# A decoder layer on one core: loads with long rows, the context first, a new order of issue, and three products of zeros at TensorE's start

**Trace summary.** One profiled execution on the slowest core, in us unless ns is written; L12 is line 12 of the kernel. 1 busy time (PEld: TensorE's weight loads), 2 busy tenths in 40 slices (PEclk: granted clock), 3 DMA queues, 4 the chain that ended last, 5 costly groups with the idle time before them and its releaser, 6 DMA issues.

```text
span 502.9 us, 8312 instructions
## 1 busy us (share of the span) xinstructions
PE 464.4 (92%) x2960; PEld 310.7 (62%) x2960; DVE 370.9 (74%) x789; ACT 283.0 (56%) x563; POOL 173.2 (34%) x178
## 2 busy tenths in 40 slices
PE   2979999889999999999999999999999999999593
PEld 2544765647775775658675777558675775585371
DVE  3755899987578957599588958896688976875433
ACT  4575787657663765547654565547653665444020
POOL 1221145357434334224333433342242433423211
PEclk9999999999999999999999999999999999999787
DMA  8950201002702100020100400120000200000000
GB/s 231 358 178 7 80 1 42 2 2 57 216 2 61 46 1 1 0 83 4 42 1 22 104 2 2 42 64 1 1 2 0 65 1 1 23 1 6 17 21 21
DMA packets 12154, 22.74 MB, mean 45 GB/s; under 512 B 2129, under 2 KB 2513, under 8 KB 11985
## 3 DMA queue, kind: packets, MB, share of 16 engines
q1 hardware_dynamic: 12112, 22.21, 14.5%
HBM read 20.11 MB, written 2.10 MB: 44 GB/s over the span
## 4 chain that ended last, share of the span: by engine, by line
PE 78%; DVE 11%; ACT 5%; issue 3%; POOL 2%; DMA 1%; SPq 0%; POOLq 0%; ACTq 0%; DVEq 0%
PE bank L514 45%; PE bank L522 17%; PE bank L694 5%; PE bank L659 4%; PE bank L600 3%; PE bank L594 1%; PE bank L666 1%; PE bank L617 1%; DMA cw<-in_wq 1%; DVE x L955 1%; ACT ekt L1070 1%; DVE cs L802 1%; DVE eq L930 1%; ACT eqt L1070 1%; DVE norms L807 1%
## 5 line engine op out<-in xcount | busy, mean ns | idle before, releaser
L1336 POOL TENSOR_TENSOR eq<-eq,qrec 128x512 f32<-128x512 f32 x64 | 70.6, 1102 | 149.2 <-DVE qrec L939 149.1
L1070 ACT ACTIVATE ekt<-bank 128x512 f32<-128x512 f32 x64 | 38.2, 596 | 43.3 <-PE bank L659 21.6
L925 DVE TENSOR_REDUCE qmax<-bank 128x8 f32<-128x512 f32 x64 | 43.5, 679 | 23.4 <-PE bank L514 23.1
L514 PE MATMUL bank<-down_sb,cw 128*128 128x512 f32 x128 | 59.7, 594 | 0.0
L1070 ACT ACTIVATE eqt<-bank 128x512 f32<-128x512 f32 x64 | 38.2, 596 | 36.9 <-PE bank L522 33.6
L1173 ACT ACTIVATE ek<-bank,kneg 128x512 f32<-128x512 f32 x64 | 43.9, 686 | 26.2 <-DVE kneg L911 25.8
L911 DVE TENSOR_REDUCE kneg<-bank 128x1 f32<-128x512 f32 x64 | 43.6, 681 | 20.1 <-PE bank L514 19.7
L935 DVE TENSOR_REDUCE qsum<-eq 128x8 f32<-128x512 f32 x64 | 43.3, 676 | 13.2 <-ACT eq L1191 12.7
L930 DVE TENSOR_TENSOR eq<-bank,qmax 128x512 f32<-128x512 f32 x64 | 43.8, 684 | 11.4 <-PE bank L522 10.8
L1329 POOL TENSOR_TENSOR prob<-prob,srec 128x512 f32<-128x512 f32 x32 | 33.5, 1049 | 52.5 <-DVE srec L889 52.5
L1191 ACT ACTIVATE eq<-eq 128x512 f32<-128x512 f32 x64 | 40.1, 628 | 18.9 <-DVE eq L930 18.4
(11 more groups left out here) (132 smaller groups left out, 1072.6 us busy)
## 6 DMA issues: line engine op xcount, KB each, us to landing
c<-in_ctx SPq DMA_DIRECT2D x16, 256.0 KB, 5.0
xt_in<-in_xt SPq DMA_DIRECT2D x8, 256.0 KB, 2.5
ct<-in_ctx_t SPq DMA_DIRECT2D x8, 256.0 KB, 3.0
x<-in_x SPq DMA_DIRECT2D x8, 256.0 KB, 4.7
down_sb<-in_up_w SPq DMA_DIRECT2D x4, 512.0 KB, 8.5
down_sb<-in_down_w SPq DMA_DIRECT2D x1, 2048.0 KB, 10.7
out<-cw SPq DMA_DIRECT2D x8, 256.0 KB, 2.0
cw<-in_wq SPq DMA_DIRECT2D x4, 272.0 KB, 4.2
```

Source lines behind the costliest of these rows:

```text
L514: ins = pe.matmul(o, l, r, start=start and j == 0, stop=stop and j == n - 1)
L925: dve.tensor_reduce(qmax[:, v, :], heads(BQ[:]), ALONG_FREE, ALU.max).then_inc(u_max.sem, 1)
L1070: return act.activation(o, i, ACT.Copy, scale=scale)
L1336: pool.tensor_tensor(w, w, qrec[:, v, :, None].broadcast_to([P, XH, XD]), ALU.mult)\
```

**Starting point.**

- time, median of 3 runs: 506.47 us
- time of the profiled execution: 504.69 us
- its span: 502.9 us
- granted TensorE clock, mean: 0.984
- TensorE busy: 464.4 us (92%), 2960 products
- VectorE busy: 370.9 us (74%)
- ScalarE busy: 283.0 us (56%)
- GpSimd busy: 173.2 us (34%)
- DMA: 12154 packets, 22.74 MB; 2129 packets under 512 B
- chain that ended last: PE 78%, DVE 11%, ACT 5%

**Computes.**

```python
x = _layernorm(x + attn(x))            # 32 heads of 16, one shared key and value head, causal, ALiBi
x = _layernorm(x + xattn(x, ctx_4096)) # below
x = _layernorm(x + ffn(x))             # top-2 of 8 router logits, shared and routed path

# xattn: channels are the 64 positions, n the 512 columns, 8 heads of 64
q = softmax(split_heads(Wq @ x), axis=-2) * scale
k = softmax(split_heads(Wk @ context), axis=-1)
v = split_heads(Wv @ context)
ctx = einsum('bhdn,bhen->bhde', k, v)
out = einsum('bhde,bhdn->bhen', ctx, q)
out = Wout @ out + b_out; out = (out - mean) * rsqrt(var + 1e-05) * g

# ffn
h = relu(x @ up_w) ** 2; shared = h @ down_w
routed = ((x @ fc1_w) @ expert_w * sum(top2 logits)) @ fc2_w
out = layernorm(shared + routed) * ln_gamma + ln_beta
```

**Modification.** The host lays every weight out as it lies in the chip's memory: rows of 128 partitions, each one long stretch, copies for the upper and lower 64 partitions made on the host, `fc1` with the gate, gamma with beta, the value and output weights of the cross-attention together, bias and gain as columns of the tables. Each becomes one load (`wq` and `up` two). The load of the context and of its key weights is issued ahead of `xt` and `wq`. TensorE's program begins with a wait for the zeroed tile `vout` and three float32 products of it, 128x128 by 128x512, into bank C0, which nobody reads. All of `WHEN` is a new table; for pair 0 the first keys stand ahead of `project_in`, and `split_xw` of the queries' weights stands earlier. The waits follow the new loads (`c_load` counts 16 a load where it counted 32, the tables' semaphore stands for that of the bias). The operations of the layer are the same.

```diff
@@ WHEN, the numbers of issue of SyncE @@
-        "load_c": [[0], [133], [464], [1164], [1539], [2131], [2730], [3052]],
-        "load_xt": [[1], [135], [463], [784], [1303], [1658], [2314], [2728]],
-        "load_x": [[134], [466], [1163], [1538], [2315], [2731], [3214], [3809]],
-        "late_loads": [[136, 1162]],
-        "load_ct": [[465], [785], [1165], [1659], [2130], [2729], [3251], [3807]],
-        "store": [[2129], [2637], [3215], [3808], [4220], [4515], [4685], [4853]],
+        "load_ct": [[0], [690], [1134], [1554], [2394], [2666], [3221], [3765]],
+        "load_xt": [[1], [118], [337], [680], [1339], [1784], [2389], [2634]],
+        "late_loads": [[108, 1124]],
+        "load_x": [[109], [113], [1129], [1516], [2054], [2629], [3184], [3770]],
+        "load_c": [[110], [123], [685], [1139], [1789], [1869], [2639], [3189]],
+        "store": [[2007], [2644], [3195], [3594], [4186], [4441], [4632], [4799]],
@@ WHEN, TensorE, two operations @@
-        "project_in": [[91, 106], [482, 501], [842, 857], [1395, 1415], [1954, 1978], [2462, 2481], [3011,
...
-        "keys": [[134, 164, 188, 214, 240, 266, 293, 326], [408, 451, 477, 522, 553, 583, 618, 652], [785, 828,
...
+        "keys": [[67, 91, 124, 165, 190, 238, 286, 324], [365, 392, 438, 487, 514, 565, 600, 634], [759, 807,
...
+        "project_in": [[109, 133], [443, 462], [816, 835], [1377, 1396], [1902, 1921], [2413, 2433], [2972,
...
@@ -437,9 +441,7 @@
 
             def load_c(p):
                 cs_l.wait(sp, p, 0)
-                for twice in range(2):
-                    sp.dma_start(c2[twice * SEQ:(twice + 1) * SEQ], ctx[p].rearrange("(b c) n -> c b n", b=2))\
-                        .then_inc(c_load.sem, 16)
+                sp.dma_start(c2[:], ctx[p]).then_inc(c_load.sem, 16)
 
             def load_ct(p):
                 t_ps.wait(sp, p, 0)
@@ -452,38 +454,31 @@
             def late_loads(part):
                 if part == 0:
                     sp.wait_ge(lo_a, KC)
-                    sp.dma_start(fc2_sb, fc2_w.rearrange("(k p) n -> p k n", p=P)).then_inc(ld_fc2, 16)
+                    sp.dma_start(fc2_sb, fc2_w).then_inc(ld_fc2, 16)
                 else:
                     sp.wait_ge(lo_c, KC)
-                    sp.dma_start(down_sb[:], down_w.rearrange("(k p) n -> p k n", p=P)).then_inc(ld_down, 16)
-
+                    sp.dma_start(down_sb[:], down_w).then_inc(ld_down, 16)
+
+            load_c(0)
+            sp.dma_start(ek[:, 1, :], xwk_t).then_inc(ld_xwk, 16)
             load_xt(0)
-            for k in range(KC):
-                sp.dma_start(wq_sb[:, k, :], wq[k * P:(k + 1) * P, :]).then_inc(ld_wq[k], 16)
-            load_c(0)
-            for twice in range(2):
-                sp.dma_start(ek[twice * XD:(twice + 1) * XD, 1, :], xwk_t).then_inc(ld_xwk, 16)
+            for h in range(2):
+                ks = slice(h * KC // 2, (h + 1) * KC // 2)
+                sp.dma_start(wq_sb[:, ks, :], wq[:, ks, :]).then_inc(ld_wq[h], 16)
             sp.dma_start(tab[:], tables).then_inc(ld_tab, 16)
-            sp.dma_start(eqt[:, 0].rearrange("p k n t -> p (k n t)"), bias_rows.rearrange("p s n -> p (s n)")).then_inc(ld_bias, 16)
-            sp.dma_start(bout[:], xb_out.partition_broadcast(P)).then_inc(ld_xb, 16)
-            for b in range(2):
-                sp.dma_start(bcol[b * SEQ:(b + 1) * SEQ, :], xb_out.rearrange("(o n) -> o n", n=1)).then_inc(ld_xb, 16)
-                sp.dma_start(gcol[b * SEQ:(b + 1) * SEQ, :], xg.rearrange("a c n -> (a c) n")).then_inc(ld_xb, 16)
+            sp.dma_start(eqt[:, 0].rearrange("p k n t -> p (k n t)"), bias_rows.rearrange("p s n -> p (s n)"))\
+                .then_inc(ld_bias, 16)
+            sp.dma_start(eqt[0:XD, 1].rearrange("p k n t -> p (k n t)"), xw_vo).then_inc(ld_xwv, 16)
+            sp.dma_start(mt[:].rearrange("p k b o -> p (k b o)"), xwq_t).then_inc(ld_xwq, 16)
             load_ct(0)
-            sp.dma_start(x2[0:XD, :], xwv).then_inc(ld_xwv, 16)
-            sp.dma_start(eqt[0:XD, 1].rearrange("p k n t -> p (k n t)")[:, 0:DM], xwout_t).then_inc(ld_xwv, 16)
-            for twice in range(2):
-                sp.dma_start(mt[twice * XD:(twice + 1) * XD].rearrange("p k b o -> p (k b o)"),
-                             xwq_t).then_inc(ld_xwq, 16)
             sp.dma_start(wo_sb[:], wo).then_inc(ld_wo, 16)
             load_x(0)
-            for k in range(KC):
-                sp.dma_start(up_sb[:, k, :], up_w[k * P:(k + 1) * P, :]).then_inc(ld_up[k], 16)
-            sp.dma_start(gate_sb, gate_w.rearrange("(k p) n -> p k n", p=P)).then_inc(ld_gate, 16)
-            sp.dma_start(fc1_sb, fc1_t.rearrange("(l p) k -> p l k", p=P)).then_inc(ld_fc1, 16)
-            sp.dma_start(expert_sb, expert_w.rearrange("(l p) m -> p l m", p=P)).then_inc(ld_fc1, 16)
-            sp.dma_start(gamma[:], ln_gamma.partition_broadcast(P)).then_inc(ld_gb, 16)
-            sp.dma_start(beta[:], ln_beta.partition_broadcast(P)).then_inc(ld_gb, 16)
+            for h in range(2):
+                ks = slice(h * KC // 2, (h + 1) * KC // 2)
+                sp.dma_start(up_sb[:, ks, :], up_w[:, ks, :]).then_inc(ld_up[h], 16)
+            sp.dma_start(fc1_gate_sb, fc1_gate).then_inc(ld_fc1, 16)
+            sp.dma_start(expert_sb, expert_w).then_inc(ld_expert, 16)
+            sp.dma_start(gb[:], gamma_beta).then_inc(ld_gb, 16)
 
             def work(due):
                 for _, part in due("late_loads"):
@@ -533,17 +528,18 @@
 
 
             def vout_product():
-                pe.wait_ge(ld_xwv, 32)
+                pe.wait_ge(ld_xwv, 16)
+                vo = eqt[0:XD, 1].rearrange("p k n t -> p (k n t)")
                 for h in range(XH):
-                    ins = pe.matmul(B2[0:XD, h * SEQ:(h + 1) * SEQ], x2[0:XD, h * XD:(h + 1) * XD],
-                                    eqt[0:XD, 1].rearrange("p k n t -> p (k n t)")[:, h * SEQ:(h + 1) * SEQ],
-                                    start=True, stop=True)
+                    ins = pe.matmul(B2[0:XD, h * SEQ:(h + 1) * SEQ], vo[:, h * XD:(h + 1) * XD],
+                                    vo[:, DM + h * SEQ:DM + (h + 1) * SEQ], start=True, stop=True)
                 ins.then_inc(vout_ps, 1)
 
             def fold(part):
                 o = (C0, C1)[part % 2]
                 if part < 2:
-                    pe.wait_ge(ld_fc1, 32)
+                    pe.wait_ge(ld_fc1, 16)
+                    pe.wait_ge(ld_expert, 16)
                     product(o[:], [(expert_sb[:, l, part * P:(part + 1) * P], fc1_sb[:, l, :]) for l in range(LC)],
                             True, True).then_inc(fold_ps, 1)
                 else:
@@ -793,6 +789,10 @@
                 for p, part in due("shared"):
                     shared(p, part)
 
+
+            pe.wait_ge(zeroed, 2)
+            for _ in range(3):
+                pe.matmul(C0[:], vout[:, 0, :], vout[:, 0:KC, :].rearrange("p h n -> p (h n)"), start=True, stop=True)
             drive("pe", work)
 
         @block.vector
...
@@ the arrays that the host lays out @@
@@ -1383,20 +1383,31 @@
+    bias, gain = v["xattn_b_out"].reshape(SEQ), v["xattn_g"].reshape(SEQ)
+
+    def rows_first(w, k):
+
+        return w.reshape(k, P, -1).transpose(1, 0, 2)
+
-        "ctx": ctx, "ctx_t": ctx.reshape(PAIRS, P, KC, P).transpose(0, 3, 2, 1),
-        "wq": _np.concatenate([v["attn_Wkv"], v["attn_Wq"]], 1),
+        "ctx": _np.tile(ctx.reshape(PAIRS, 2, SEQ, DM).transpose(0, 2, 1, 3), (1, 2, 1, 1)),
+        "ctx_t": ctx.reshape(PAIRS, P, KC, P).transpose(0, 3, 2, 1),
+        "wq": rows_first(_np.concatenate([v["attn_Wkv"], v["attn_Wq"]], 1), KC),
-        "xwq_t": v["xattn_Wq"].T, "xwk_t": xwkv[0:DM].T,
-        "xwv": xwkv[DM:].reshape(XH, XD, XD).transpose(1, 0, 2).reshape(XD, DM),
-        "xwout_t": v["xattn_Wout"].reshape(SEQ, XH, XD).transpose(2, 1, 0).reshape(XD, DM),
-        "xb_out": v["xattn_b_out"], "xg": v["xattn_g"],
-        "gate_w": v["ffn_gate_w"], "up_w": v["ffn_up_w"], "down_w": v["ffn_down_w"], "fc1_t": v["ffn_fc1_w"].T,
-        "fc2_w": v["ffn_fc2_w"], "expert_w": v["ffn_expert_w"], "ln_gamma": v["ffn_ln_gamma"],
-        "ln_beta": v["ffn_ln_beta"],
+        "xwq_t": _np.tile(v["xattn_Wq"].T, (2, 1)), "xwk_t": _np.tile(xwkv[0:DM].T, (2, 1)),
+        "xw_vo": _np.concatenate([xwkv[DM:].reshape(XH, XD, XD).transpose(1, 0, 2).reshape(XD, DM),
+                                  v["xattn_Wout"].reshape(SEQ, XH, XD).transpose(2, 1, 0).reshape(XD, DM)], 1),
+        "up_w": rows_first(v["ffn_up_w"], KC), "down_w": rows_first(v["ffn_down_w"], IC),
+        "fc1_gate": _np.concatenate([rows_first(v["ffn_fc1_w"].T, LC).reshape(P, -1),
+                                     rows_first(v["ffn_gate_w"], KC).reshape(P, -1)], 1),
+        "fc2_w": rows_first(v["ffn_fc2_w"], LC), "expert_w": rows_first(v["ffn_expert_w"], LC),
+        "gamma_beta": _np.tile(_np.stack([v["ffn_ln_gamma"], v["ffn_ln_beta"]])[None], (P, 1, 1)),
-    laid["tables"], laid["bias_rows"] = shape_tables()
```

(132 more changed lines are left out.)

162 lines of the change are left out of this document (38 added, 124 removed), and 90 rows, old and new, of the table WHEN.

**Outcome.** The edit saved 0.93% of the run time.

The changed kernel took 501.22 us, the median of 4 runs (500.56 to 502.19), beside 506.17 us for the kernel before: a ratio of 0.9907, with a 95% interval of 0.9879 to 0.9936. It is faster by 4.95 us as the medians have it. That is 2.5 us under the span of before, so the two traces show about half of the distance of the medians. The rest is that the profiled execution of before (504.69 us) lies 1.5 us under its median and that of the changed kernel 1.0 us above: single executions spread (before: 502.33 to 506.86 us in 33 later runs).

A forecast was written before the change was run, and what follows sets the result against it. TensorE, nearly always busy after the head, was taken as the bound, so earlier work ends the kernel earlier. Gains of 1.4 + 2.7 + 1 = 5.1 us, less some 0.5, give 4.6 us less: 501.9 us, range 498.5 to 505.5.

The forecast's parts named there:

- two units of keys: Head, before the input projection: about two units of keys fit into TensorE's idle time, 2.7 us together.
- fewer stalls on loads: Up to 40 us: fewer TensorE stalls on loads may give 1 us, of 3.7 us idle from 10 on.
- The projection's place: Head: the input projection starts later, near 11 us, because 768 KB more stands ahead of it.
- at full pace: Input projection in the head: runs in 3.2 us where 4.60 were taken, 1.4 us saved.
- 2.6 to 4.7 were put down: Start of TensorE's program: three zero products from about 2 us take about 2.6 to 4.7 us, ending near 7.
- the reordered middle and the tail: After the head: some 0.5 us lost again in the reordered middle and the serial tail.
- The rival, 508.5 us: Head and pairs 1 to 7: idle keys' chains, slower pace, delayed projection, worse-fitting order; slower by over 0.5%, chance 0.08.

**Why the prediction was right, and which of its terms were not.**

**The outcome.** Forecast were 501.9 us (498.5 to 505.5) and a gain; measured were 501.22 us against 506.17. The main cause is the new order of the head: the context and its key weights are loaded first, the first keys of the cross-attention start at 7.02 us where they started at 15.92, and since TensorE is busy nearly all the time after the head, what is won there ends the kernel earlier. Four runs show it. With `xt` and `wq` loaded ahead of the context again and all else left as in the change, the kernel took 507.23 us where the change took 502.05 on the same chip. With the new order of issue only up to about 85 us and the old one from there, it took 500.93 us beside 505.60, the whole gain. With the new layout of the loads alone, in the old order, it took 505.20 us beside 505.60, ratio 1.0001. And without the three products of zeros the changed kernel took 501.45 us, still ratio 0.9934.

**Where the order wins.** The prediction let two units of keys fill TensorE's wait for the projection's weights. Only the first did (7.02 to 7.9 us); the second started at 10.65, later than the projection's start in the kernel before, 9.87. Compare the two kernels with the same new loads and no zeros, at a point which both reach with the same TensorE operations behind them (the last product of the first half of the third pair's projection): the old order reaches it at 89.40 us, the new one at 87.42. TensorE's idle time up to 20 us is 9.75 and 9.64 us, and from there to this point 4.31 and 2.95. So of the 1.98 us, 0.11 are idle time in the wait that was to be filled, 1.36 are shorter waits behind 20 us, and 0.5 are busy time. Whether those waits are shorter because the keys are ahead or because the stages up to 85 us stand in another sequence is open: no run has the early keys with the old sequence behind them.

**Nothing from the loads' form.** The prediction added 1 us for fewer stalls on loads up to 40 us. The stalls did get shorter, TensorE's idle time from 20 to 40 us fell from 2.91 to 2.12 us, but they are no stalls on loads: with the long rows alone it stayed at 2.91, and in the kernel before TensorE's longer waits in that stretch are four, of 0.20 to 0.78 us, each for a result of ScalarE; after the change one of 0.39 us for GpSimd stands among them. What the long rows did is this. They cut the packets from 12154 to 7896. Alone, in the old order, they freed the DMA after 28 us, for which no engine had waited, and let the projection start at 8.92 us instead of 9.87; in that profile it ran slowly throughout, 5.82 us instead of 4.60, and ended at 14.74 us as before (14.47). The time over 12 runs did not move. The Trainium skill, on the page "DMA: Bandwidth & Descriptors", in "Specifications", wants transfers of at least 512 B for the full rate; the traces agree in so far as the loads ended sooner with fewer small packets (those under 512 B fell from 2129 to 880, while the total fell too), and show that the end of the last loads bounded nothing here.

**The projection's place.** It was foretold to start near 11 us; it started at 12.59, against 9.87 before. The weights were not what came last: ScalarE took up their first half at 8.73 us and never waited for the second; it had two splits, an exponential of the keys and two more splits to do in turn (1.20 + 0.67 + 1.20 us), with VectorE's low parts behind. The delay was counted, but as a wait for DMA, and it was 1.6 us too small. A third unit of keys ran between the two halves of the projection, so that TensorE was not idle for it.

**The step that failed: "at full pace".** The prediction let the zeros bring the projection down from 4.60 to 3.2 us, a gain of 1.4 us. In the profiled run of the change the projection's 24 products took 2.24 us for the first half (12.59 to 14.83), slow for the first six, and 1.6 for the second (15.66 to 17.25): 3.8 us in all, 0.8 us saved. In a second profile of the same kernel the first half took 2.7 us, nearly all of it slow. The granted clock read 0.50 from 11 to 14 us in the first of them, the lower of the two levels (1.2 GHz of 2.4). What goes with it is the idle stretch behind the zeros: from 7.9 to 10.65 us TensorE had nothing to do. Three further products of zeros in just that stretch brought the 24 products to the full pace, 0.125 us from one to the next, and the kernel took 500.68 us beside 502.05. The pace is firm for these profiled executions, one of each kernel; the gain of 1.4 us in time is likely and no more, as the intervals overlap. The Trainium skill, on the page "TensorE: Matmul & The Clock Gate", in "What's actually happening", says that the slow state is the default and that activity releases it; by the section "HAM oscillation — how this bites in real kernels" a wait between groups of products brings the slow state back. The traces agree with both: the kernel before started slowly and rose at 12.75 us, and the zeros put on it by themselves, with 3.5 us of idleness behind them, left the whole projection slow, 5.82 us.

**What the zeros are worth.** The three products took 4.5 to 5.4 us in the traces, where 2.6 to 4.7 were put down, and still ended near 7 us. Without them the changed kernel took 501.45 us, ratio 0.9934; with them the ratios were 0.9907 and 0.9928. Put on the kernel before by themselves they gave 504.90 us beside 505.60, ratio 0.9982 (0.9957 to 1.0007). Each of these points to a gain between nothing and 1.4 us, and none sets it apart from nothing. This stays open. Most of the gain is there without them.

**A sum that was met in part by luck.** Three terms made up 5.1 us: two units of keys in idle time 2.7, the full pace 1.4, fewer stalls on loads 1; less 0.5 for the reordered middle and the tail. At the point with equal work behind it near 90 us the new order and the early context are worth 2.0 us (87.42 beside 89.40, without zeros) and the zeros 0.5 to 1.05 more (86.37 and 86.88 in two profiles of the change). So the head gives 2.6 to 3.1 us beside 89.46 of the kernel before, where 5.1 were added up. The middle is not the small loss that was put down: at the end of the last pair's projection the profile of the change is only 0.6 us ahead (368.09 beside 368.69), at the last router 2.7 again (471.98 beside 474.70). With the new order up to 85 us alone these two distances are 2.3 and 2.5 us. The medians give 4.0 to 4.95 us. A part of what is missing to that is the profiled execution of the kernel before: the kernel with the long rows alone, which has the same order and the same median within 0.4 us, is beside it at 285 us, and 1.0 us behind it at the last projection. The rest is not settled, and single executions of the kernel before spread over 5 us (502.33 to 507.59). That the sum came within 1 us of the measured time is therefore in part luck: its direction and its place were right, its terms were too large by the traces.

**The other side.** The rival, 508.5 us, rested on idleness behind the first keys, a fall in pace and a later projection. All three came, and were smaller than the gain; a new order that fits the later pairs worse, which it wanted as well, did show in the middle and was made good by the end. Where the context was late as well, the kernel did end on that side, at 507.23 us.

**What to carry to other kernels.**

In a kernel whose busiest engine is full after the head, ask which work can start on the first bytes to land, and load and issue that first. The new issue order needs the loads to follow it: with the context late it was slower than the old one by 1.2 us (507.23 beside 506.07). The early load with the old issue order was not run. A better form of loads pays only if an engine waits for the last of them; see first who waits. Products of zeros at the start want work right behind them, real or of zeros, without a gap; and a run without them tells what they are worth, here nothing that could be told from none. And compare the traces of two orders at a point that both reach with the same work behind it: the turn of the keys of the third pair's self-attention, which has one turn of queries more ahead of it in the new order, is at 91.24 and 88.59 us, 2.65 us apart, where a point with equal work a little earlier shows 3.1.

**What the runs showed of the hardware.**

The same products ran slowly for different lengths of time in different executions of nearly the same head: the projection was slow for 12 of 24 products, for six, for all or for none. In the kernel before the granted clock reads 1.00 for 10 to 12.75 us while products of 272 columns follow each other every 0.225 us, and goes on reading 1.00 when they do so every 0.125 us; in the change it reads 0.50 once the pace has risen and fallen again; so there the distance of two products tells the clock, and the column doesn't until it has changed once.

The serial tail has the same thing. The 48 products of the last pair's router and hidden layer are one piece of the chain in each profile. In the change they took

```profile
471.98 11.53 PE bank L509 x48
```

and in the kernel with three more products of zeros behind the first keys, 460 us after these,

```profile
471.42 8.75 PE bank L509 x48
```

with a mean granted clock over 460 to 480 us of 0.83 and of 1.00. In the other profiles this piece took 10.07 to 11.33 us. A part of the spread of single executions can be this: up to 2.8 us between two profiles from one piece, by how the clock falls in a tail where TensorE waits for VectorE and GpSimd.
